# Routed attention: transposes in place of diagonal products, query tiles in twos in the two column halves

**Trace summary.** How to read it: one execution, slowest core, us unless ns; L and a number is a source line. 1 busy time by engine, 2 the same in 40 slices (tenths; PEclk the granted TensorE clock), 3 DMA queues, 4 the chain that set the end, 5 groups by cost and what they waited for, 6 DMA issues and landing times. The chain is left out here.

```text
span 2855.2 us, 51515 instructions; the slowest of 8 cores (2835.6 to 2855.2 us)
## 1 busy us (share of the span) xinstructions
PE 2231.5 (78%) x17744; PEld 1476.3 (52%) x17744; DVE 1859.7 (65%) x5016; ACT 1491.7 (52%) x3439; POOL 1091.3 (38%) x1046
## 2 busy tenths in 40 slices
PE   6999958873998433339999999996947588888886
PEld 3555635552555322225666666665735356666665
DVE  4999747662998399926666656652134477777775
ACT  3999727772887123214444444441312366666665
POOL 1000046541000088864455445520010566666662
PEclk7999969995999566669999999998966699999998
DMA  3222020001000012263333343201000311111100
GB/s 111 69 66 65 27 72 20 20 14 53 17 18 14 20 47 81 73 147 80 87 81 78 69 90 77 67 1 60 1 19 2 97 40 29 49 56 49 33 19 14
DMA packets 96987, 144.88 MB, mean 51 GB/s; under 512 B 14365, under 2 KB 64330, under 8 KB 95530
## 3 DMA queue, kind: packets, MB, share of 16 engines
q1 hardware_dynamic: 96474, 141.07, 18.9%
q0 software_dynamic: 256, 0.52, 0.1%
HBM read 103.27 MB, written 24.71 MB: 45 GB/s over the span
## 5 line engine op out<-in xcount | busy, mean ns | idle before, releaser
L762 DVE CUSTOM_DVE_ANT_0 l2a_att_s<-l2a_att_ps,mask 128x128 f32<-128x128 f32 (+7 forms) x256 | 192.3, 755 | 259.5 <-PE l2a_att_ps L656 220.2
L652 PE MATMUL l2a_att_ps<-l2a_att_kT,l2a_att_qT 128*128 128x512 f32 (+3 forms) x768 | 307.5, 510 | 31.3 <-POOL l2a_att_qT L594 29.7
L728 ACT ACTIVATE l2a_att_pT<-l2a_att_ps 128x128 f32<-128x128 f32 (+2 forms) x192 | 94.1, 491 | 366.9 <-PE l2a_att_ps L676 366.9
L603 POOL TENSOR_SCALAR l2a_att_diag<-ident,l2a_att_factor,l2a_weight 128x128 f32<-128x128 f32 x128 | 117.1, 915 | 285.7 <-DVE l2a_att_ratio L773 285.7
L722 ACT ACTIVATE l2a_att_s<-l2a_att_s,l2a_att_least 128x128 f32<-128x128 f32 (+7 forms) x256 | 195.4, 765 | 35.2 <-DVE l2a_att_least L762 35.2
L652 PEld LDWEIGHTS l2a_att_ps<-l2a_att_kT,l2a_att_qT 128*128 128x128 f32 x768 | 127.1, 192 | 117.0 <-issue 108.6
L676 PE MATMUL l2a_att_ps<-l2a_att_diag,l2a_att_s 128*128 128x128 f32 x1152 | 179.0, 292 | 2.3 <-POOL l2a_att_diag L603 2.3
L676 PEld LDWEIGHTS l2a_att_ps<-l2a_att_diag,l2a_att_s 128*128 128x128 f32 x1152 | 142.8, 191 | 40.1 <-issue 34.8
L762 DVE CUSTOM_DVE_ANT_0 l0a_att_s<-l0a_att_ps,l0a_att_bias 128x1024 f32<-128x1024 f32 x128 | 155.4, 1215 | 10.8 <-DMA l0a_att_bias<-l0a_vec 10.5
L1134 PE MATMUL l3f_layers_ps<-l3f_layers_wqkv,l3f_layers_hT 128*128 128x512 f32 x288 | 148.6, 641 | 12.9 <-DMA l3f_layers_wqkv<-in_L_ffn_Wqkv 12.9
L722 ACT ACTIVATE l0a_att_s<-l0a_att_s,l0a_att_least 128x1024 f32<-128x1024 f32 x128 | 148.5, 1160 | 16.8 <-DVE l0a_att_least L762 16.6
(11 more groups left out here) (531 smaller groups left out, 5838.9 us busy)
## 6 DMA issues: line engine op xcount, KB each, us to landing
l2a_att_q_raw<-l2a_q SPq DMA_DIRECT2D x32, 512.0 KB
l0a_att_bias<-l0a_vec SPq DMA_DIRECT2D x16, 960.0 KB
l3f_layers_wqkv<-in_L_ffn_Wqkv SPq DMA_DIRECT2D x6, 1536.0 KB, 8.8
l2a_q<-l2a_route_q_stage SPq DMA_DIRECT2D x8, 1024.0 KB, 5.3
l2a_k<-l2a_route_k_stage SPq DMA_DIRECT2D x8, 1024.0 KB, 5.3
l2a_att_k_raw<-l2a_k SPq DMA_DIRECT2D x16, 512.0 KB
l2a_att_k_raw<-l2a_k SPq DMA_DIRECT2D x32, 256.0 KB
l2a_att_k_code<-l2a_code SPq DMA_DIRECT2D x32, 256.0 KB
```

What stands on the lines that cost most here:

```text
L603: pool.tensor_scalar(diag[:, n % DIAGS, :], S.ident[:], factor[:, n % BUFS, 0:1], slot_weight(2 * (n // J) + b)[:, qt, 0:1], ALU.mult, ALU ...
L652: mm = pe.matmul(banks[:, j // BANK, 0:m], qT[b][:, at:at + P], kT[b][:, j:j + m], start=True, stop=(slots == 1))
L728: act.activation(into, source, ACT.Copy).then_inc(pT_ready[i], 1)
L762: dve.tensor_tensor_reduce(s[:, n % BUFS, slot, 0:n_keys], source, add, 1.0, 3.0e38, ALU.add, ALU.min, least[:, n % BUFS, slot:slot + 1]). ...
```

**Starting point.**

| | us |
|---|---|
| median of 3 measured runs | 2961.02 |
| lowest, highest | 2857.77, 2970.76 |
| the profiled execution's own time | 2856.95 |
| its span (core 1, the slowest of 8; the others from 2835.6) | 2855.2 |
| busy in the span: TensorE, VectorE, ScalarE, GpSimd | 2231.5, 1859.7, 1491.7, 1091.3 |
| first and last score matmul and product of the routed attention | 1267.2, 1930.7 |

**Task.**

```python
B, N, H, KV, D, K_NODES, TOP_K = 2, 1024, 16, 4, 64, 4, 2
logits = (x @ wr).reshape(B, N, H, K_NODES).transpose(0, 2, 1, 3)
tk_vals, tk_idx = jax.lax.top_k(logits, TOP_K)
tk_w = jax.nn.softmax(tk_vals, axis=-1)
member = jax.nn.one_hot(tk_idx, K_NODES, dtype=jnp.float32).sum(axis=-2) > 0
pos = jnp.cumsum(m_i, axis=2) - m_i
...
for n in range(K_NODES):
    p = pos[..., n]
    qr = q * cos_c[p] + _rotate_half(q) * sin_c[p]
    kr = k * cos_c[p] + _rotate_half(k) * sin_c[p]
    scores = jnp.einsum('bhid,bhjd->bhij', qr, kr) * SCALE
    mk = member[..., n][:, :, None, :]
    scores = jnp.where(causal[None, None] & mk, scores, NEG)
    probs = jax.nn.softmax(scores, axis=-1)
    outs.append(jnp.einsum('bhij,bhjd->bhid', probs, v))
gathered = jnp.take_along_axis(jnp.stack(outs, axis=3), tk_idx[..., None], axis=3)
y = (tk_w[..., None] * gathered).sum(axis=3)
return y.transpose(0, 2, 1, 3).reshape(B, N, H * D) @ wo
```

**Patch.** Only the routed attention (two slots) is touched:

- The query tiles of a head come in the order 0, 1, 6, 7, 2, 3, 4, 5. The products with v of two jobs that follow each other are done together, block by block in turns: the even tile into the lower half of PSUM's partitions (TensorE columns 0 to 63), the odd one into the upper. One evacuation of 128 partitions serves both.
- The turn is a transpose. The factor of the first slot, now with its weight, is multiplied in by ScalarE ahead of the sum (a Copy with a scale, in place), after VectorE has computed the factors of both slots. VectorE adds the second slot times its factor.
- GpSimd builds no diagonals and copies no v; the products read v where it lies. GpSimd codes the queries of later heads after a wait for the job's sum; VectorE codes those of the first head.
- Exponentials run three jobs ahead, and four turned jobs are kept instead of two.
- The output of the attention lies as 16 heads by 512 columns, with even tiles in the lower partitions; the output projection multiplies each half for itself, 64 rows at a time.

```diff
--- before.py
+++ after.py
@@ -405,11 +405,14 @@
...
-    tile_order = [t for pair in zip(range(NT // 2), reversed(range(NT // 2, NT))) for t in pair] if causal else list(range(NT))
+    if slots > 1:
+        tile_order = [0, 1, 6, 7, 2, 3, 4, 5]
+    else:
+        tile_order = [t for pair in zip(range(NT // 2), reversed(range(NT // 2, NT))) for t in pair] if causal else list(range(NT))
     jobs = [(b, qt) for b in range(2) for qt in tile_order]
     J, PAIRS = len(jobs), heads // 2
-    AHEAD, EXP_AHEAD, BUFS = (4, 2, 7) if slots == 1 else (4, 2, 6)
-    DIAGS, ROW_TILE = 3, 32
+    AHEAD, EXP_AHEAD, BUFS = (4, 2, 7) if slots == 1 else (4, 3, 6)
+    ROW_TILE, TURNED = 32, 2 * slots
     LAST = PAIRS * J
@@ -454,19 +457,19 @@
...
             k_coded, q_coded = [sem("k_coded0"), sem("k_coded1")], [sem("q_coded0"), sem("q_coded1")]
-            diag, diag_ready = sb("diag", [P, DIAGS, P]), sem("diag_ready")
         PLACES = DW // D if GROUPS > 1 else 2
-        v = [sb(f"v{place}", [P, NT, DW]) for place in range(PLACES)]
-        no_v = sb("no_v", [P, DW])
+        if slots == 1:
+            v = [sb(f"v{place}", [P, NT, DW]) for place in range(PLACES)]
+            no_v = sb("no_v", [P, DW])
         if bias_rows is not None:
...
         if slots > 1:
-            ratio = sb("ratio", [P, BUFS])
+            scaled = sem("scaled")
         s = sb("s", [P, BUFS, slots, L])
         least = sb("least", [P, BUFS, slots])
-        pT = sb("pT", [P, 2, L])
+        pT = sb("pT", [P, TURNED, L])
         total, factor = sb("total", [P, BUFS, slots]), sb("factor", [P, BUFS, slots])
@@ -493,11 +496,11 @@
...
             engine.wait_ge(turned, turned_before[n] + i + 1)
-            if n >= 2:
-
-                engine.wait_ge(multiplied, n - 1)
+            if n >= TURNED:
+
+                engine.wait_ge(multiplied, (n - TURNED) // slots + 1)
             w = len(quads(n)[i]) * P
-            return pT[:, n % 2, i * BANK:i * BANK + w], turn_bank(turned_before[n] + i)[:, 0:w]
+            return pT[:, n % TURNED, i * BANK:i * BANK + w], turn_bank(turned_before[n] + i)[:, 0:w]
@@ -554,16 +557,18 @@
...
             w, w_dram = w_out
+            w_copies = GROUPS if slots == 1 else 2
             rows = w_dram.rearrange("(h d) e -> d h e", h=OT.shape[1])
-            for c in range(GROUPS):
-                sp.dma_start(w[c * DW:c * DW + rows.shape[0]], rows).then_inc(w_loaded, 16)
-            sp.wait_ge(w_loaded, 16 * GROUPS)
+            for c in range(w_copies):
+                sp.dma_start(w[c * rows.shape[0] if slots > 1 else c * DW:][0:rows.shape[0]], rows).then_inc(w_loaded, 16)
+            sp.wait_ge(w_loaded, 16 * w_copies)
...
         def _(pool):
-            for t in (*v, no_v):
-                pool.memset(t[:], 0.0)
-            pool.drain().then_inc(zeroed, 1)
+            if slots == 1:
+                for t in (*v, no_v):
+                    pool.memset(t[:], 0.0)
+                pool.drain().then_inc(zeroed, 1)
@@ -591,16 +596,8 @@
...
                     pool.wait_ge(q_raw_ready, 16 * 4 * (h + 1))
-                pool.tensor_tensor(qT[b][:, at], q_raw[:, at], q_code[:, at], ALU.mult).then_inc(q_coded[b], 1)
-
-            def diagonal(n):
-
-                b, qt = jobs[n % J]
-                pool.wait_ge(factored, n + 1)
-                if n >= DIAGS:
-
-                    pool.wait_ge(turned, turned_before[n - DIAGS + 1])
-                pool.tensor_scalar(diag[:, n % DIAGS, :], S.ident[:], factor[:, n % BUFS, 0:1], slot_weight(2 * (n // J) + b)[:, qt, 0:1], ALU.mult, ALU.mult).then_inc(diag_ready, 1)
+                if h:
+                    pool.tensor_tensor(qT[b][:, at], q_raw[:, at], q_code[:, at], ALU.mult).then_inc(q_coded[b], 1)
@@ -610,20 +607,16 @@
...
                         code_k(h, i)
-                    for i in range(4):
+                    for i in range(4 * h):
                         code_q(h, i)
-                    values(0, h)
-                for n in range(LAST):
-                    diagonal(n)
+                for n in range(AHEAD, LAST):
                     coming, step = (n - AHEAD) // NT + 2, (n - AHEAD) % NT
-                    if n >= AHEAD and coming < heads:
+                    if coming < heads:
                         if step < 2:
...
                         elif step < 6:
+                            pool.wait_ge(combined, n)
                             code_q(coming, step - 2)
-                    coming = n // NT + 1
-                    if n % NT == 2 and 2 <= coming < heads:
-                        values(coming // 2, coming % 2)
@@ -663,17 +656,11 @@
...
                     pe.wait_ge(combined, n + 1)
-                    if slots > 1:
-                        pe.wait_ge(diag_ready, n + 1)
                 if use >= TURNS:
...
                 for j, kt in enumerate(quads(n)[i]):
-                    into, block_s = turn_bank(use)[:, j * P:(j + 1) * P], s[:, n % BUFS, 0, kt * P:(kt + 1) * P]
-                    if slots == 1:
-                        mm = pe.transpose(into, block_s, S.ident[:])
-                    else:
-                        mm = pe.matmul(into, block_s, diag[:, n % DIAGS, :], start=True, stop=True)
+                    mm = pe.transpose(turn_bank(use)[:, j * P:(j + 1) * P], s[:, n % BUFS, 0, kt * P:(kt + 1) * P], S.ident[:])
                 mm.then_inc(turned, 1)
@@ -695,6 +682,22 @@
...
                     mm = pe.matmul(out[c * DW:(c + 1) * DW, :], no_v[:], pT[:, n % 2, 0:P], start=True, stop=True)
+                mm.then_inc(multiplied, 1)
+
+            def duo_product(d):
+
+                h, out = d // (NT // 2), ps[:, 2 * UNITS + TURNS + d % SUMS, 0:P]
+                if d >= SUMS:
+
+                    pe.wait_ge(evacuated, d - SUMS + 1)
+                blocks = [keys(jobs[(2 * d + i) % J][1]) // P for i in range(2)]
+                for kt in range(max(blocks)):
+                    for i in range(2):
+                        if kt % 4 == 0 and kt < blocks[i]:
+                            pe.wait_ge(*copied(2 * d + i, kt // 4))
+                        if kt < blocks[i]:
+                            mm = pe.matmul(out[i * D:(i + 1) * D, :], v_sb[:, kt, h // group * D:(h // group + 1) * D],
+                                           pT[:, (2 * d + i) % TURNED, kt * P:(kt + 1) * P], start=(kt == 0), stop=(kt + 1 == blocks[i]))
                 mm.then_inc(multiplied, 1)
@@ -707,9 +710,15 @@
...
                 turn(n, 1)
-                if n:
+                if slots > 1:
+                    if n and n % 2 == 0:
+                        duo_product(n // 2 - 1)
+                elif n:
                     product(n - 1)
-            product(LAST - 1)
+            if slots > 1:
+                duo_product(LAST // 2 - 1)
+            else:
+                product(LAST - 1)
@@ -727,13 +736,24 @@
...
+            def scale(n):
+
+                act.wait_ge(factored, n + 1)
+                x = s[:, n % BUFS, 0, 0:keys(jobs[n % J][1])]
+                act.activation(x, x, ACT.Copy, scale=factor[:, n % BUFS, 0:1]).then_inc(scaled, 1)
+
...
                 exp(n)
+            if slots > 1:
+                scale(0)
+                scale(1)
             for n in range(LAST):
...
                     copy_out(n, i)
+                if slots > 1 and n + 2 < LAST:
+                    scale(n + 2)
@@ -741,6 +761,11 @@
...
                 dve.drain().then_inc(zeroed, 1)
+            else:
+                dve.wait_ge(q_raw_ready, 16 * 4)
+                for i in range(4):
+                    at = slice(i * BANK, (i + 1) * BANK)
+                    dve.tensor_tensor(qT[0][:, at], q_raw[:, at], q_code[:, at], ALU.mult).then_inc(q_coded[0], 1)
@@ -770,20 +795,20 @@
...
                     dve.drain()
-                    last = dve.scalar_tensor_tensor(out=ratio[:, at:at + 1], in0=total[:, at, 0:1], scalar=factor[:, at, 1:2],
-                                                    in1=slot_weight(2 * (n // J) + b)[:, qt, 1:2], op0=ALU.mult, op1=ALU.mult)
+                    last = dve.tensor_tensor(factor[:, at, :], factor[:, at, :], slot_weight(2 * (n // J) + b)[:, qt, :], ALU.mult)
                 last.then_inc(factored, 1)
...
                 p = [s[:, at, slot, 0:keys(jobs[n % J][1])] for slot in range(slots)]
-                factors(n)
-                dve.drain()
                 if slots == 1:
+                    factors(n)
+                    dve.drain()
                     dve.tensor_scalar(p[0], p[0], factor[:, at, 0:1], None, ALU.mult).then_inc(combined, 1)
                 else:
-                    dve.scalar_tensor_tensor(out=p[0], in0=p[1], scalar=ratio[:, at:at + 1], in1=p[0], op0=ALU.mult, op1=ALU.add).then_inc(combined, 1)
+                    dve.wait_ge(scaled, n + 1)
+                    dve.scalar_tensor_tensor(out=p[0], in0=p[1], scalar=factor[:, at, 1:2], in1=p[0], op0=ALU.mult, op1=ALU.add).then_inc(combined, 1)
@@ -803,20 +828,42 @@
...
                     lowest(n, slot)
```

(69 more changed lines are left out.)

**Effect.**

| | before | after |
|---|---|---|
| median, us | 2915.29 (4 runs) | 2740.91 (4 runs) |
| lowest and highest, us | 2857.77, 2970.76 | 2730.68, 2857.02 |
| the profiled execution's own time | 2856.95 | 2730.68 |
| its span, slowest core | 2855.2 | 2728.8 |
| first score to last product of the routed attention | 1267.2 to 1930.7: 663.5 | 1261.4 to 1800.2: 538.8 |

What follows compares the result with a forecast made beforehand. TensorE was taken to set the pace in the routed attention. Savings of 64 + 56 + 4 less 15 and 10, about 100 us, counted from the low end of the measured times, gave 2760 us, 8 times in 10 within 2715 to 2875.

Steps and rivals of the forecast that it cites:

- the full engine decides: Routed attention: TensorE busy all 80 of 80 us, so a microsecond taken from it counts until another engine or handover binds.
- Turns, priced at 64 us: Routed attention on TensorE: transposes replace matmuls with a diagonal, 0.11 us saved per block, 576 blocks, 64 us.
- Products, priced at 56 us: Routed attention's products: matmuls in different columns overlap; 16 saved steps of about 0.22 us in 16 heads give 56 us.
- Holes, priced at 15 us: Routed attention: the new handover (factors, scale, combine) and uneven tile order should leave holes of about 15 us.
- Work on the other engines: Routed attention: 98 us of scalings bring ScalarE to about 400 us, VectorE stays near 390, both under TensorE's 530.
- The way to the slower side: ScalarE's in-order chain stalls TensorE at large tile pairs, granted clock falls, stage grows to some 700 us: 2895 us; slower 0.05.
- Start, priced at 4 us: Start of the routed attention: head 0's queries coded on VectorE let it begin earlier, some 4 us gained.
- The output projection, priced at up to 10 us more: Output projection: twice the matmuls on half the rows, up to 10 us more.

**Why the prediction was right.**

The forecast was 2760 us within 2715 to 2875, 97 us under the profiled execution before; the profiled execution after took 2730.68 us, 126 less, and the ratio was 0.9559. The direction and the mechanism held, and the gain was larger than forecast.

**The cause.** TensorE filled the routed attention before the change (80.00 of 80 us busy at full granted clock) and nearly fills it after (78.63 of 80), so the stage shrank by what its instructions shrank: from 663.5 to 538.8 us, 124.7 us. Two terms make it up: a turn is one instruction of TensorE in place of two, and the products of two query tiles run side by side in the two column halves. Runs separate them. With the turns put back as matmuls against the identity the stage grew by 66.8 us. With both tiles' products in one column half, still in turns, it grew by 42.8 us (15 blocks then took 3.42 us where they take 1.90). With the turns put back and, at once, the tiles of a pair one after the other in their two halves it grew by 90.5 us, where the two alone gave 66.8 and 19.4. The forecast's claim that the full engine decides, and that the work moved to the others is hidden, held: without ScalarE's 128 scalings the stage was only about 4.5 us shorter.

**Turns, priced at 64 us.** Four blocks of 128 by 128 went from 1.00 us (start to start) to 0.49 us, 0.13 us a block where the forecast took 0.11. It had divided spans whose ends hold a tail, and took off somewhat too much for it. A head has six groups of four blocks and two each of three, two and one; they save 0.50, 0.38, 0.28 and 0.11 us by the timelines with and without transposes, about 73 us in 16 heads. The Trainium skill, "TensorE: Matmul & The Clock Gate", section Terms, says that transpose mode is four times faster for 32-bit data; here a block fell by a factor of two, and the measurement decides.

**Products, priced at 56 us.** As single jobs, one query tile after the other as before the change, the products cost 9.0 us of TensorE a head, in pairs 5.0: 64 us in 16 heads. The forecast counted 16 saved steps a head of 0.22 us, and left out that four runs of matmuls replace eight. The runs split the 64 us. With pairs in one column half a head takes 8.4 us, so putting two together saves about 9 us of fixed cost. With the tiles of a pair one after the other in two halves it takes 7.1 us: 21 us more is saved at the joint alone, where the first tile's matmuls end and the second's begin, about 0.34 us a joint. That the first matmuls of the second tile overlap the last of the first is how I read it. Alternation gives the other 34 us. The Trainium skill, "TensorEngine Tiling (Array Packing)", section Key Properties, says that different tiles of the array can load weights and multiply in parallel; the runs agree, with 15 blocks in 3.42 us in one half and 1.90 us in two, and they show that the order decides how much of it comes, with 3.04 us for the same blocks in two halves, one tile after the other.

**Holes, priced at 15 us.** TensorE idled 10 us in a stretch of 480 us, 0.7 us once a head. With the tiles one after the other there were no holes in that stretch, and 34 us of longer products made the stage only 19.4 us longer, so they are worth about 14 us. The size was right; of the reason only a part is borne out. The forecast named the handover from factors to scaling to sum, and the uneven tile order. Without ScalarE's scalings and the wait for them the stage took 532.9 to 535.8 us on the six cores with the clock of the kernel after, about 4.5 us less than its 539.0, of which some 2 us are a shorter wait of the first turns, but the holes of once a head stayed: 9.5 us on core 0, where it had 10.1 in the kernel after. What ends them is VectorE reading a score bank. They come at the same place of each head, after the pair with 7 and 8 blocks, which may point to the tile order; no run changed that order, so this stays open.

**Work on the other engines.** ScalarE was put at about 400 us of the stage and VectorE at 390. ScalarE went from 288 to 373 us and VectorE from 397 to 362, of which the evacuations gave 18.6 us and the sum of the two slots 16.5. The scalings have 98.6 us, as forecast from exponentials of the same width. The way to the slower side, that ScalarE stalls TensorE and the granted clock falls, did not come: the granted clock was 1.00 over the 480 us.

**Start, priced at 4 us.** TensorE waited 28.1 to 30.2 us for the first coded queries before, and 26.5 to 29.6 us after, on the eight cores: about 2 us less on average. The profiled cores' first score matmuls, 1267.2 and 1261.4 us, are not a measure of it, as other cores of the same executions began up to 17 us earlier.

**The output projection, priced at up to 10 us more.** This step missed. 256 instructions on 64 rows take 14.3 us, where 128 on all rows took 14.2 us. Run one half of the rows after the other they take 26.1 us at full clock: matmuls on the two row halves overlap when they alternate, just as those on the column halves do. The forecast had used that for the columns and not for the rows.

With the measured sizes (turns, products, start, holes) the sum is 73 + 64 + 2 - 14 = 125 us against 126 measured. The forecast's sum was 99: the turns were put 9 us too low and the products 8, and the 10 us of the projection did not come.

**What to carry to other kernels.**

Where TensorE is full, count what each matmul leaves unused: 64 columns or 64 rows let a second matmul run beside it, and most of that comes only if the two that follow each other in the program lie in different halves (15 blocks took 3.42 us in one half, 3.04 in two halves one after the other, 1.90 in turns). So alternate at the finest grain. Price such a pair from the longer of its two members (1.90 us for 7 and 8 blocks, 1.89 for 8 alone), and give the same credit to every place where the new layout allows it. Work moved from the full engine to one that was busy 0.44 of the time was nearly free here; how much lead the handover needs was not tested.

Before a stage is compared between two runs, look at its granted clock and at more than one core. Without the scalings the slowest core had a stage 3.3 us longer than that of the kernel after, with a clock of 0.83 in a window of 60 us, and six cores at 0.99 or 1.00 over the stage's middle had one 4.5 us shorter.

**What the runs showed of the hardware.**

- Two runs of matmuls in different column halves, one after the other, save time where they meet: 0.37 or 0.38 us for the three larger pairs of tiles and 0.21 for the smallest, where one block takes 0.21.
- A full engine does not always keep its clock. With the projection's row halves one after the other, 256 matmuls took 26.1 or 26.2 us on four cores and 47.2 to 47.6 on the other four. On core 7 the granted clock went from 1.00 (2.4 GHz) to 0.50 (1.2 GHz) within 4 us of the projection's start and stayed there, while TensorE was busy 5.00 of every 5 us. In the 10 us ahead of the projection TensorE had been busy 5.60 or 5.61 us at full clock on each of the four cores that fell, but 5.59 us at full clock on core 4 too, which did not fall. Why these four fell stays open.
- VectorE's sum of two slots of 512 columns took 0.75 us where none of GpSimd's coding instructions fell on it, and 1.12 or 1.73 us where one did, depending on which began when. In all it took 113.2 us when it waited for ScalarE's scaling and 136.6 us when it did not, with the same shapes: the wait shifts its start against GpSimd's work. All of the difference is in the widths that fall on that work.
